# A graph network on one core: edge flags spread by TensorE with a broadcast record column as stationary operand, the second set inside the update stage, and a 16-bit index row for the rank one-hots

### Which function is being tuned?

```python
x = x + gatv2_x3(relu(layernorm(x)), src, dst, edge_attr_32)    # segment max, sum and sum over dst
x = x + gcn(relu(layernorm(x)), src, dst)                       # segment sum with degrees, self loops
x = x + spmm_x3(relu(layernorm(x)), src, dst, edge_weight)      # three hops: segment sum over src
x = x + gated_dense(relu(layernorm(x)), src, dst)               # 8 heads, softmax gate
return x
```

### Which lines change?

The flags of the dst order no longer go through a diagonal matrix made on VectorE. TensorE takes the record's column, read as the upper 16 bits of each float and repeated 128 times with stride 0, as stationary operand and the identity as moving operand, once per tile of 125 edges and per flag. VectorE brings the start flag into its form (plus or minus 1e30) as it takes it out of PSUM, and the pass over the whole array is gone. The flags of the src order are made in the same way inside `gcn_update`, which now loads their records too; the second call of `flags` is gone. The row of indices 0 to 511 against which the one-hots of `ranks` are compared is int16 in place of float32.

```diff
-def flags(nc, K, at, table, words, outs, width):
...
-                        nc.vector.tensor_tensor(diag[:, n], K.identb[0:P, 0:P].unsqueeze(1).to_broadcast((P, T, P)),
-                                                rec[u][:, :, w:w + 1].to_broadcast((P, T, P)), ALU.mult)
-                    nc.vector.drain().then_inc(s.s_diag, 1)
...
+def flag_columns(rec, t, word):
+    half = 2 * word + 1
+    return rec[:].bitcast(BF16)[:, t, half:half + 1].to_broadcast((P, D))
+
+def flags(nc, K):
+    with phase(nc, "flags_d", ["s_ps", "s_start", "s_last"], ["rec"]) as (block, s):
+        rec = [s.sb(f"rec{u}", [P, T, REC]) for u in range(SLOTS)]
+        ps_start = [s.ps(f"start{b}", [D, T, P]) for b in (0, 1)]
+        ps_last = [s.ps(f"last{b}", [D, T, P]) for b in (0, 1)]
...
+                    if again_chunk(n):
+                        sp.wait_ge(s.s_ps, c - SLOTS + 1)
+                        hold(sp, s)
+                    sp.dma_start(rec[w][0:LOW], rows_of(K.recd, at)[0:LOW]).then_inc(s.rec[w], 16)
+                    sp.dma_start(rec[w][LOW:P], rows_of(K.recd, at)[LOW:P]).then_inc(s.rec[w], 16)
+            chunk_steps(sp, K, 0, body)
...
+            for c in range(K.NCH):
+                w, b = c % SLOTS, c % 2
+                pe.wait_ge(s.rec[w], turn(c, w) * MOVED + MOVED)
+                if c > 1:
+                    pe.wait_ge(s.s_start, c - 1)
+                    pe.wait_ge(s.s_last, c - 1)
+                for t in range(T):
+                    nc.tensor.matmul(ps_start[b][:, t, :], flag_columns(rec[w], t, R_NSTART), K.identb[0:P, 0:P],
+                                     start=True, stop=True)
+                    last = nc.tensor.matmul(ps_last[b][:, t, :], flag_columns(rec[w], t, R_NLAST), K.identb[0:P, 0:P],
+                                            start=True, stop=True)
+                last.then_inc(s.s_ps, 1)
...
+                nc.scalar.copy(K.nlast[:, c * CH:(c + 1) * CH], row(ps_last[c % 2])).then_inc(s.s_last, 1)
...
+                nc.vector.tensor_scalar(K.nstart[:, c * CH:(c + 1) * CH], row(ps_start[c % 2]), 2 * BIG, -BIG,
+                                        ALU.mult, ALU.add).then_inc(s.s_start, 1)
...
 def gcn_update(nc, K):
...
+        recj = [s.sb(f"recj{u}", [P, T, 4]) for u in range(SLOTS)]
+        ps_f = s.ps("f", [D, T, P])
...
+                        sp.wait_ge(s.s_flag, c - SLOTS + 1)
+                        hold(sp, s)
+                    sp.dma_start(recj[w][0:LOW], rows_of(K.recj, at)[0:LOW]).then_inc(s.recj[w], 16)
+                    sp.dma_start(recj[w][LOW:P], rows_of(K.recj, at)[LOW:P]).then_inc(s.recj[w], 16)
                     sp.dma_start(rec[w][0:LOW], rows_of(K.recd, at)[0:LOW]).then_inc(s.rec[w], 16)
...
+                    pe.wait_ge(s.recj[w], turn(c, w) * MOVED + MOVED)
+                    pe.wait_ge(s.s_put, c)
+                    for t in range(T):
+                        last = nc.tensor.matmul(ps_f[:, t, :], flag_columns(recj[w], t, J_NSTART),
+                                                K.identb[0:P, 0:P], start=True, stop=True)
+                    last.then_inc(s.s_flag, 1)
                     pe.wait_ge(s.s_y, c + 1)
...
                     nc.scalar.copy(yst[:], ps_s[:]).then_inc(s.s_ys, 1)
+                    act.wait_ge(s.s_flag, c + 1)
+                    nc.scalar.copy(K.nstartj[:, bass.ds(at, CH)], ps_f[:].rearrange("p t e -> p (t e)")).then_inc(s.s_put, 1)
...
-            K.iota, K.part = sb(c1, "iota", [D, LO]), sb(c1, "part", [D, 1])
+            K.iota, K.part = sb(c1, "iota", [D, LO], I16), sb(c1, "part", [D, 1])
...
-                flags(nc, K, "flags_d", K.recd, (R_NSTART, R_NLAST), (K.nstart, K.nlast), REC)
-                start_form(nc, K, "bounds", True)
+                flags(nc, K)
...
+                K.nstartj = K.nlast
                 gcn_update(nc, K)
-                K.nstartj = K.nlast
-                flags(nc, K, "flags_j", K.recj, (J_NSTART,), (K.nstartj,), 4)
```

More of the change, by code:

```diff
@@ L12 @@
 from contextlib import ExitStack, contextmanager
-F32, I32, BF16 = mybir.dt.float32, mybir.dt.int32, mybir.dt.bfloat16
+F32, I32, BF16, I16 = mybir.dt.float32, mybir.dt.int32, mybir.dt.bfloat16, mybir.dt.int16
 ALU, ACT = mybir.AluOpType, mybir.ActivationFunctionType
@@ L431, in _, with body @@
+def flags(nc, K):
[3 more added lines that the diff above has]
+        ps_last = [s.ps(f"last{b}", [D, T, P]) for b in (0, 1)]
+        row = lambda ps: ps[:].rearrange("p t e -> p (t e)")
         @block.sync
         def _(sp):
[L433 to L439, removed]
+            def body(n, u, stage):
+                if c := stage(0):
+                    c, w, at = c
+                    if again_chunk(n):
[4 more added lines that the diff above has]
+            chunk_steps(sp, K, 0, body)
+        @block.tensor
+        def _(pe):
+            for c in range(K.NCH):
[10 more added lines that the diff above has]
+                last.then_inc(s.s_ps, 1)
+        @block.scalar
+        def _(act):
+            for c in range(K.NCH):
+                act.wait_ge(s.s_ps, c + 1)
+                nc.scalar.copy(K.nlast[:, c * CH:(c + 1) * CH], row(ps_last[c % 2])).then_inc(s.s_last, 1)
@@ L452, in _ @@
[L452 to L471, removed]
+            for c in range(K.NCH):
+                v.wait_ge(s.s_ps, c + 1)
+                nc.vector.tensor_scalar(K.nstart[:, c * CH:(c + 1) * CH], row(ps_start[c % 2]), 2 * BIG, -BIG,
+                                        ALU.mult, ALU.add).then_inc(s.s_start, 1)
@@ L834, in _, with start_factors @@
             chunk_steps(v, K, 5, body)
-def start_form(nc, K, at, bounds):
-    with phase(nc, at, []) as (block, s):
+def start_factors(nc, K):
+    with phase(nc, "factors", []) as (block, s):
         @block.vector
         def _(v):
[L842 to L845, removed]
+            nc.vector.tensor_scalar(K.nstart[:], K.nstart[:], 0.0, None, ALU.is_gt)
 def gcn_messages(nc, K):
@@ L1042, in gcn_update @@
 def gcn_update(nc, K):
-    names = ["s_y", "s_xp", "s_ys", "s_yt", "s_mm", "s_x2", "s_sd", "s_sc", "s_h", "s_sth"]
-    with phase(nc, "upd", names, ["rec", "ld", "gat", "stx"]) as (block, s):
+    names = ["s_y", "s_xp", "s_ys", "s_yt", "s_mm", "s_x2", "s_sd", "s_sc", "s_h", "s_sth", "s_flag", "s_put"]
+    with phase(nc, "upd", names, ["rec", "ld", "gat", "stx", "recj"]) as (block, s):
         rec = [s.sb(f"rec{u}", [P, T, REC]) for u in range(SLOTS)]
@@ L2124, in build @@
                     spread_back(nc, K, f"spread{l}", K.hd)
-                start_form(nc, K, "factors", False)
+                start_factors(nc, K)
                 gcn_messages(nc, K)
                 spread_back(nc, K, "spread_u", K.u)
+                K.nstartj = K.nlast
                 gcn_update(nc, K)
-                K.nstartj = K.nlast
-                flags(nc, K, "flags_j", K.recj, (J_NSTART,), (K.nstartj,), 4)
                 for n in range(3):
```

### Where does the old version spend its time?

The page is one execution under the profiler, slowest core; times in us unless marked ns, Lnnn a source line. Parts: engine busy times, 40 slices in busy tenths (PEclk is TensorE's granted clock), DMA queues, the critical chain, the costliest instruction groups (busy, mean ns, idle before and its releaser), DMA issues. The chain is left out here.

```text
span 5220.0 us, 59933 instructions
## 1 busy us (share of the span) xinstructions
PE 3146.5 (60%) x11618; PEld 1736.6 (33%) x11618; DVE 3434.8 (66%) x11144; ACT 2266.7 (43%) x5188; POOL 2288.7 (44%) x1913
## 2 busy tenths in 40 slices
PE   4776777773766584861214533332322389999998
PEld 1223444450444242441113412222322233333333
DVE  6995666663766686875455533445445378888888
ACT  2335877873554252543541210002323255555554
POOL 3556766712663452524314447777888800000000
PEclk9998999985787796985556655555555599999999
DMA  2003444432332131216649923443333322222221
GB/s 108 0 0 78 119 113 113 117 104 57 84 86 66 40 62 31 60 44 134 167 112 192 218 49 77 79 79 82 81 79 80 74 77 81 77 79 81 75 81 62
DMA packets 663013, 443.52 MB, mean 85 GB/s; under 512 B 280210, under 2 KB 589695, under 8 KB 662403
## 3 DMA queue, kind: packets, MB, share of 16 engines
q1 hardware_dynamic: 388376, 261.22, 18.1%
q0 software_dynamic: 128000, 96.21, 9.8%
q10 hardware_dynamic: 146381, 83.38, 5.7%
HBM read 233.67 MB, written 210.61 MB: 85 GB/s over the span
## 5 line engine op out<-in xcount | busy, mean ns | idle before, releaser
L1964 PE MATMUL last_ps_z<-k_w,last_at 128*128 128x512 f32 x1568 | 746.8, 609 | 0.0
L2058 DVE SCALAR_TENSOR_TENSOR last_res<-last_zc,last_gate,last_res 128x128 f32<-128x128 f32 (+1 forms) x1960 | 558.2, 346 | 41.9 <-issue 1.3
L608 POOL DMA_INDIRECT gat_g<-gat_out,gat_rec x200 | 252.3, 1261 | 399.8 <-DMA gat_rec<-records_d 314.1
L1964 PEld LDWEIGHTS last_ps_z<-k_w,last_at 128*128 128x128 f32 x1568 | 275.2, 190 | 319.8 <-issue 319.8
L608 POOL DMA_INDIRECT gat_g<-in_x,gat_rec x200 | 254.0, 1270 | 267.5 <-issue 244.6
L2019 ACT ACTIVATE last_zc<-last_ps_z 128x768 f32<-128x768 f32 x392 | 319.8, 816 | 63.1 <-PE last_ps_z L1964 44.9
L1227 POOL DMA_INDIRECT hop_g<-hop,hop_rec x200 | 251.5, 1258 | 91.3 <-issue 57.3
L1352 POOL DMA_INDIRECT gate_g<-hops_sum,gate_rec x200 | 244.2, 1221 | 76.2 <-issue 60.4
L1340 POOL DMA_INDIRECT node_rows<-gate_row,gate_rec x200 | 250.2, 1251 | 61.0 <-issue 60.4
L1544 POOL DMA_INDIRECT first_recinf<-node_info,first_recidx x200 | 242.4, 1212 | 77.0 <-issue 60.6
L1374 PE MATMUL gate_ps_m<-k_ident,gate_msg 125*128 125x125 f32 x100 | 27.4, 429 | 383.8 <-DVEq L1468 383.8
(11 more groups left out here) (334 smaller groups left out, 9051.6 us busy)
## 6 DMA issues: line engine op xcount, KB each, us to landing
node_rows<-first_row SPq DMA_DIRECT2D x97, 528.0 KB
last_row<-node_rows SPq DMA_DIRECT2D x97, 528.0 KB
first_x<-in_x SPq DMA_DIRECT2D x97, 256.0 KB
out<-last_res SPq DMA_DIRECT2D x97, 256.0 KB
gat_out<-gat_orow SPq DMA_DIRECT2D x75, 224.0 KB
hop<-hop_orow ACTq DMA_DIRECT2D x50, 224.0 KB
gat_rec<-records_d SPq DMA_DIRECT2D x75, 84.0 KB
k_keyb_src<-in_src ACTq DMA_DIRECT2D x1, 6000.0 KB, 19.5
```

The source lines that it names most:

```text
L608: nc.gpsimd.indirect_dma_start(g[w][:, k * T + t, :], None, src[:, :], bass.IndirectOffsetOnAxis(ap=rec[w][:].bitcast(I32)[:, t, word:word ...
L1964: return nc.tensor.matmul(ps_z[b][0:q, hs, :], at_[c % 2][:, t, 0:q], K.w3[:, hs, :], start=start, stop=not start)
L2058: nc.vector.scalar_tensor_tensor(out=res[w][0:q, t, :], in0=zc[c % 2][0:q, t, k, :], scalar=gate[c % 3][0:q, t, k:k + 1], in1=before, op0= ...
```

### What were the times without the change?

| what | before |
|---|---|
| median of 3 runs | 5228.34 us (5224.92 to 5232.48) |
| profiled execution | 5221.8 us, span 5220.0 us |
| granted TensorE clock, mean | 0.762 |
| busy: PE / DVE / ACT / POOL | 60% / 66% / 43% / 44% |
| rank tiles, 57 to 400 us: DVE busy | 332.84 of 343 us |
| update stage, 2839 to 2981 us: packets of the gathers' queue, share of 16 transfer engines | 4846, 25.1% |

### Did it help?

Change in run time: -2.2%.

The changed kernel took 5115.85 us (median; 5109.45 to 5119.16) against 5230.41 us, 115 us less: a ratio of 0.978, 95% interval 0.9763 to 0.9797. The forecast was 5128 us with 5095 to 5165.

A forecast was written before the change was run, and what follows sets the result against it. Three places ordered by barriers were taken to add: ranks -27, first flags -35, second flags -47, record loads in the update stage +9, sum -100 us from 5228, so 5128 us, 8 times in 10 within 5095 to 5165.

The forecast's parts named there:

- The ranks: 27 us forecast: Rank tiles: int16 one-hots on VectorE save 31 us over 100 tiles, of which 27 were taken.
- The discount from 31 to 27 for new waits: Rank tiles: part of the 31 us saved may reappear as waits, so only 27 were taken.
- The first flags: 35 us forecast: First flags and their bounds pass: 74 us of serial handshakes become 39, so 35 us are saved.
- the chunk's pace, 1.4 us in the sum: First flags: each chunk takes 1.4 us, so 25 chunks and 4 us of filling make 39 us.
- The second flags: 47 us forecast: Second flags: the 47 us stage vanishes, its matmuls and copies moving into waits of the update stage.
- The update stage: 9 us more forecast: Update stage: transfer engines are at 0.97, so the added record loads cost 0.17 of 52 us, 9 us.
- The way to end slower: Update stage: small packets cost 118 ns each, 92 us, and int16 brings nothing: 5238 us; slower had chance 0.03.

### Why was the prediction right?

The change took 115 us off, 100 were forecast, and the reasons held: each of the three places lay on the path by itself. Of the 112 us between the two traces, 31 lie in the rank tiles, where VectorE's comparisons run at twice the rate an element, 41 in the first flags, mostly because their steps now overlap, and 47 in the second flags, whose stage is gone. Two gains were forecast too small, and one cost probably too large.

**The ranks: 27 us forecast, 31 measured.** The step was that VectorE sets the pace of these tiles (busy 332.84 of 343 us) and that the int16 row lets it run at the rate of the pass over 12,500 16-bit elements that took 3.42 us. It did: the 512-wide comparison went from 482 to 349 ns and the cost of an element from 0.52 to 0.25 ns. With only the int16 row put into the kernel before, the rank tiles ended 30.7 us earlier and the kernel took 5206 us against 5237, 31 us less. The discount from 31 to 27 for new waits was not needed. The Trainium skill, "VectorE: DVE Perf Modes", section "What auto-detection actually checks", says that the engine takes its twofold mode for a single source and a destination in SBUF whose outer dimensions fit, and its fourfold mode if every tensor is 16-bit with step 1 besides; the trace agrees, with an element's cost halved from float32 to int16, to 0.25 ns against 0.27 for bf16 into bf16.

**The first flags: 35 us forecast, 41 measured.** The direction and the cause, serial handshakes, were right. The main cause is the overlap and not the form: with the old diagonal on VectorE kept, but two PSUM pairs and record loads asked for slot by slot, the stage took 45.8 us; with the new column form in the old serial order 55.2; before 74.6, after 33.3. So the overlap is worth 22 to 29 us and the form with its merged bounds pass 13 to 19, of which the pass and the wait at the barrier ahead of it make 6 to 7.

The term that was mis-sized is the chunk's pace, 1.4 us in the sum and 1.19 us in the trace. It was derived from what one matmul is recorded to last (584 ns for 500 columns) plus its weight load, as if such durations queued. The pairs of 125 columns start 0.105 us apart at the granted clock of 0.5, the lower of the two levels, though each is recorded with 0.31 us; eight need 0.84 us, and the records' loads, at 1.19 us, are slower than that. So the sum named the wrong engine for the pace: the loads stood in no term of it, and that 1.4 came near 1.19 is partly luck. The Trainium skill, "TensorE: Matmul & The Clock Gate", section "Back-to-back issue gap", gives for an isolated matmul a gap of the columns divided by 1.2, in ns, at the lower clock; for 125 columns that is an estimate of 104 ns, and the trace agrees with 105, here in bursts of eight pairs with their weight loads.

**The second flags: 47 us forecast, 47.4 measured.** The stage is gone, and the first load of the hops follows the update stage directly. The place gives more than the form: with the same cheap form in a stage of its own behind the update the stage cost 30.5 us, and the kernel saved 89 us in place of 115. Inside the update stage the flags' matmuls fill time in which TensorE waits for VectorE. Four matmuls and one copy of one chunk, in the timeline of the changed kernel:

```profile
2811.49 0.63 PE L1117 MATMUL upd_ps_f<-k_identb,upd_recj 125*128 125x125 bf16 x4
2812.17 0.18 PEld L1124 LDWEIGHTS upd_ps_s<-k_ident,upd_vv 125*128 125x128 f32 x1 [0.31 <-DVEq L1206]
...
2815.83 0.58 ACT L1153 CAST k_nlast<-upd_ps_f 128x500 f32 x1
```

With the weight loads of the flags done, TensorE's next one still waits 0.31 us for VectorE; from 2771 to 2915 us, some 15 chunks, it does so 12 times, for 31.5 us in all:

```profile
PEld upd_ps_s L1124 <- DVEq L1206: 31.5, 12, 6.6
```

The copy lies in ScalarE's slack: it waits for its own last store of h to land before it may write h again. That wait in the kernel before (142 us of the stage), and in the changed one (144 us):

```profile
ACT upd_h L1148 <- DMA h_dst<-upd_h: 75.2, 15, 7.9
```

```profile
ACT upd_h L1166 <- DMA h_dst<-upd_h: 53.6, 15, 5.1
```

It fell from 75.2 to 53.6 us while the stage kept its length, which fits a ScalarE that comes later to a wait that ends no later. Two more traces without the flags inside have 73.3 and 81.8 us in stretches of about the same length, two more with them 41.3 and 46.9.

**The update stage: 9 us more forecast, 2 measured, within a spread of 6.** This term was probably too large: a share of 0.97 of the transfer engines was read as a limit that makes every added piece lengthen the stage. Three traces without the src flags inside have 249.4, 252.2 and 255.9 us, three with them 251.6, 257.7 and 255.3: 2.4 us more in the mean. With that spread a cost of nothing fits as well, and 9 us lie at its edge. For more pieces the price (9 us for 12,500, from the share that their loads took in their own stage) came near in size: 2000 further pieces a chunk made the stage 40 us longer where it gives 35, and the same two transfers with 125 pieces 10 us by the trace and about 5 by the kernel's time. So one set of such loads went in at little cost or none, and four more did not.

The share could not show that the stage was full. In its middle it reads 1.04, before and after, more than all of the engines' time (PE, PEld, DVE, ACT, POOL busy; clock, DMA share, GB/s):

```profile
2839.00:2981.00 142.00, 78.51 (x372) 71.26 (x372) 81.85 (x227) 35.81 (x90) 78.22 (x61) 0.62 1.04 232
```

```profile
2771.00:2915.00 144.00, 75.50 (x427) 68.37 (x426) 82.98 (x228) 44.67 (x109) 79.56 (x63) 0.69 1.04 232
```

So recorded packet times overlap. Nor is a packet's recorded time a fixed price: the same 8000 gathered packets (packets, MB, share of 16 engines) took 56 us of all engines before (22.5% of 250 us), 51 after (20.4% of 252) and 43 with the 2000 further pieces a chunk (14.4% of 296):

```profile
q0 software_dynamic: 8000, 6.52, 22.5%
```

```profile
q0 software_dynamic: 8000, 6.52, 20.4%
```

```profile
q0 software_dynamic: 8000, 6.52, 14.4%
```

Why the first set is nearly free is only argued; how the 40 us divide between the engines' own time (19 us by the busy share, which is no clean measure, as said) and records that are asked for 3 us later in a chunk stays open.

**The way to end slower did not come:** for it, a small piece would have had to cost the 118 ns of a gathered row, 92 us in the stage. Even with the 50,000 added pieces the stage grew by only 40. Its other condition, an int16 row that brings nothing, failed too: the row brought 31 us.

### What carries over to other kernels?

Before a stage's arithmetic is replaced, draw its handshakes: here two buffers and loads asked for slot by slot gave 22 to 29 of the 41 us, whichever engine did the work, and the loads then set the floor. A small stage between barriers was better dissolved into one that waits anyway, although that one's transfer engines show a share of 0.97; whether they are full is told by adding load, not by the share. Size TensorE's term by the distance of starts, not by recorded durations (0.105 against 0.31 us).

### What did the runs show of the hardware that was not expected?

GpSimd's comparison in the rank tiles became shorter though nothing of it changed, with the int16 row alone as with the whole change. The view of its line (min/median/max ns), before and with only the int16 row:

```profile
L331 POOL TENSOR_SCALAR rank_ohpt_src<-rank_pbi_src,k_part x100: 592/1294/1311, 57.4 to 396.4; 98x125 f32<-98x125 int32 x100
```

```profile
L331 POOL TENSOR_SCALAR rank_ohpt_src<-rank_pbi_src,k_part x100: 598/958/972, 57.3 to 365.9; 98x125 f32<-98x125 int32 x100
```

It became 336 ns shorter in the median; its shortest is 592 and 598 ns. The timelines of one tile, before and with only the int16 row, show what it runs beside:

```profile
201.37 0.47 DVE L287 TENSOR_SCALAR rank_ohc_src<-k_iota,rank_colc_src 125x512 bf16<-125x512 f32 x1
201.47 1.29 POOL L331 TENSOR_SCALAR rank_ohpt_src<-rank_pbi_src,k_part 98x125 f32<-98x125 int32 x1 [1.37 <-DVE rank_pbi_src L279]
...
202.14 0.47 DVE L287 TENSOR_SCALAR rank_ohc_dst<-k_iota,rank_colc_dst 125x512 bf16<-125x512 f32 x1
```

```profile
202.61 0.34 DVE L287 TENSOR_SCALAR rank_ohc_src<-k_iota,rank_colc_src 125x512 bf16<-125x512 int16 x1
202.74 0.96 POOL L331 TENSOR_SCALAR rank_ohpt_src<-rank_pbi_src,k_part 98x125 f32<-98x125 int32 x1 [1.38 <-DVE rank_pbi_src L279]
...
203.21 0.34 DVE L287 TENSOR_SCALAR rank_ohc_dst<-k_iota,rank_colc_dst 125x512 bf16<-125x512 int16 x1
```

It starts 0.10 and 0.13 us behind the start of the first wide one-hot and ends 0.15 and 0.15 us behind the end of the second, so its length follows VectorE's train of one-hots. From the first one's start to the second one's end that train takes 1.24 us before and 0.94 with the int16 row: 0.30 us less, and with the later start 0.33, which is the whole of what GpSimd's comparison lost. In 75 of the 100 tiles of each of the two traces it ends 0.13 to 0.16 us behind the second one-hot; in nearly all others it is done before that one starts and takes 0.81 and 0.65 us. The Trainium skill, "SBUF — State Buffer", section "SBUF: two separate sides", says that VectorE's two-port modes and GpSimd exclude each other from a shared pair of ports for whole instructions. The trace agrees that GpSimd is slowed beside them, by about 700 ns before; that either holds the ports for a whole instruction is not shown by it.
